# One normalisation for all phases of a transformer pair, with FFN weights fetched during attention

**Profile.** One profiled execution on the slowest core, in us unless ns is written; L12 is line 12 of the kernel. 1 busy time (PEld: TensorE's weight loads), 2 busy tenths in 40 slices (PEclk: granted clock), 3 DMA queues, 4 the chain that ended last, 5 costly groups with the idle time before them and its releaser, 6 DMA issues. The chain is left out here.

```text
span 2145.4 us, 31134 instructions
## 1 busy us (share of the span) xinstructions
PE 1908.7 (89%) x13120; PEld 1006.2 (47%) x13120; DVE 916.3 (43%) x1948; ACT 816.4 (38%) x1473; POOL 162.4 (8%) x157
## 2 busy tenths in 40 slices
PE   0499999999999969999959999999999997899997
PEld 0244444444444435556534444444444443466564
DVE  4456346446444333542433633542551551442332
ACT  2146336435435522222313543553453452322221
POOL 1400000000000002110040000000010000210100
PEclk9999999999999989999979999999999998999999
DMA  3200000000000044000010000000000002510000
GB/s 106 86 1 1 1 1 2 1 1 1 1 1 1 1 99 141 19 1 0 1 30 1 1 1 1 1 1 1 1 1 1 1 2 43 145 31 1 20 20 20
DMA packets 48794, 42.36 MB, mean 20 GB/s; under 512 B 16944, under 2 KB 37424, under 8 KB 48304
## 3 DMA queue, kind: packets, MB, share of 16 engines
q1 hardware_dynamic: 40720, 35.47, 5.6%
q10 hardware_dynamic: 7936, 4.91, 1.1%
HBM read 35.31 MB, written 5.06 MB: 19 GB/s over the span
## 5 line engine op out<-in xcount | busy, mean ns | idle before, releaser
L902 DVE TENSOR_REDUCE qp<-banks 128x1 f32<-128x512 f32 (+3 forms) x1024 | 442.2, 484 | 475.3 <-PE banks L637 475.1
L791 ACT ACTIVATE probs<-banks 128x512 f32<-128x512 f32 (+1 forms) x768 | 362.2, 523 | 296.6 <-PE banks L645 296.5
L645 PE MATMUL banks<-q,k_t 32*128 32x512 f32 (+3 forms) x2048 | 383.3, 469 | 0.0
L637 PE MATMUL banks<-k_t,q 31*128 31x512 f32 (+3 forms) x2048 | 383.3, 469 | 0.0
L1196 PE MATMUL banks<-fx_hi,gu 128*128 128x512 f16 (+1 forms) x704 | 268.5, 381 | 2.9 <-ACT hid L1276 2.9
L1196 PE MATMUL banks<-fx_lo,gu 128*128 128x512 f16 (+1 forms) x704 | 266.8, 379 | 0.0
L613 PE MATMUL banks<-tri,ident_b 128*128 128x128 bf16 (+1 forms) x768 | 185.7, 246 | 27.2 <-DVE qp L902 26.7
L637 PEld LDWEIGHTS banks<-k_t,q 31*128 31x128 f32 x2048 | 167.9, 184 | 84.6 <-issue 29.4
L613 PEld LDWEIGHTS banks<-tri,ident_b 128*128 128x128 bf16 x768 | 73.1, 96 | 271.1 <-DVE qp L902 126.5
L621 PE MATMUL banks<-tri_t,ident_b 128*128 128x128 bf16 (+1 forms) x768 | 178.7, 238 | 0.3 <-ACT probs L791 0.3
L1367 DVE SCALAR_TENSOR_TENSOR hid<-banks,scale_gu,hid 128x512 f32<-128x512 f32 (+1 forms) x88 | 65.9, 749 | 259.6 <-PE banks L1202 252.1
(11 more groups left out here) (158 smaller groups left out, 2187.4 us busy)
## 6 DMA issues: line engine op xcount, KB each, us to landing
w_room<-in_gate_q_t SPq DMA_DIRECT2D x20, 256.0 KB, 3.0
w_room<-in_up_q_t SPq DMA_DIRECT2D x20, 256.0 KB, 3.5
w_room<-in_down_q_t SPq DMA_DIRECT2D x20, 256.0 KB, 4.8
out<-x SPq DMA_DIRECT2D x4, 1024.0 KB, 4.3
x<-in_Wqkv_t SPq DMA_DIRECT2D x4, 768.0 KB, 7.0
x<-in_x SPq DMA_DIRECT2D x1, 3072.0 KB, 11.7
w_room<-gate_up_b_parts ACTq DMA_DIRECT2D x8, 352.0 KB, 9.2
x<-in_x SPq DMA_DIRECT2D x1, 1024.0 KB, 12.4
```

Of the source, the lines that this page charges most:

```text
L637: t = pe.matmul(dst[:, o:o + w], q1[r:r + ROWS_S, n % 2, i * P:(i + 1) * P], k_t[r:r + ROWS_S, n % 3, 0:w], start=False, stop=last, skip_g ...
L645: t = pe.matmul(dst[:, o:o + w], k_t[r:r + ROWS_T, n % 3, j * P:(j + 1) * P], q2[r:r + ROWS_T, n % 2, S - w:S], start=False, stop=last, sk ...
L791: act.activation(probs[:, (b * PAIRS + p) % 3, h, o:o + w], room(("T", b, head_unit(p, part, h)))[:, 0:w], ACT.Exp).then_inc(p_ready, 1)
L902: t = dve.tensor_reduce(qp[:, i, 2 * p + h, NEG_MAX:NEG_MAX + 1], src[:, o:o + w], AX.X, ALU.max, negate=True)
```

**Old kernel.**

| engine | busy | share |
|---|---|---|
| TensorE (PE) | 1908.7 us | 89% |
| VectorE (DVE) | 916.3 us | 43% |
| ScalarE (ACT) | 816.4 us | 38% |
| GpSimd (POOL) | 162.4 us | 8% |

**Reference program.**

```python
# B, S, D = 4, 512, 512; 32 heads of 16; FFN width 1376; low rank 32
x = x + attn_a(layernorm(x))   # clipped qkv, layernorm of q and k, ALiBi, causal softmax, Wout
x = x + ffn(layernorm(x))
x = x + attn_b(layernorm(x))   # biases, causal softmax, Wo
x = x + ffn(layernorm(x))      # the same FFN weights again
# ffn: qlinear(silu(qlinear(x, gate)) * qlinear(x, up), down)
# qlinear(x): x @ ((q - 7.5) * scale * 0.005).T + 0.02 * (x @ A @ B)
```

**Patch.** The normalised tiles, the weight buffers and their semaphores now live through the whole program, and normalisations are counted through (`q`, 0 to 15). The last batch of each phase but the last normalises and transposes batch 0 for the next phase. Attention keeps `kp`, `tmp` and `q1` in memory that is also the FFN's weight buffer: when the last k has been transposed and the values are ready, the first two weight chunks are loaded there, and after the last scores the FFN's small tables. Attention clears only the padding columns; in attention A the reciprocal root goes ahead of that. In the FFN the rounding of the low-rank down weights moves behind the first silu. The last batch is stored in four parts. Q0 and has_next stand for the count and for there being a next batch or phase.

```diff
-            def __init__(self, xn, x_hi, x_lo, stats):
-                self.xn, self.x_hi, self.x_lo = xn, x_hi, x_lo
+            def __init__(self):
+                self.xn = sb("xn", [P, NT, D], F32)
+                self.x_hi = sb("x_hi", [P, NK, S], F16)
+                self.x_lo = sb("x_lo", [P, NK, S], F16)
...
+            def rows(self, q, i):
+                return x[:, bass.ds((q % B * NT + i) * D, D)]
...
+        norm = Norm()
+        x_hi, x_lo = norm.x_hi, norm.x_lo
+        wide = sb("wide", [P, NK * 3 * D], F32)
+        scaled_out = sb("scaled_out", [P, 2, D], F32)
+        sd = sb("sd", [P, D], F32)
+        FFN_RING = 2
+        w_ring = wide[:, 0:FFN_RING * 3 * S].bitcast(I32).rearrange("p (r w n) -> p r w n", r=FFN_RING, w=3)
+        b_raw = wide[:, FFN_RING * 3 * S:FFN_RING * 3 * S + 2 * IP].rearrange("p (g n) -> p g n", g=2)
+        ad_raw = scaled_out[:, 0, 0:NC * RANK].rearrange("p (c r) -> p c r", c=NC)
+        bd_raw = scaled_out[:, 1, :]
...
+        def load_chunk(sp, c):
+            r, w = c % FFN_RING, chunk_width(c)
+            for g, name in enumerate(("gate_q_t", "up_q_t")):
+                sp.dma_start(w_ring[:, r, g, :].rearrange("p (k n) -> p k n", k=NK)[:, :, 0:w],
+                             rows(a[name])[:, :, c * P:c * P + w]).then_inc(q_in[r], 16)
+            sp.dma_start(w_ring[0:w, r, 2, :], a["down_q_t"][c * P:c * P + w, :]).then_inc(q_in[r], 16)
+
+        def load_ffn_tables(sp):
+            for rs, part in ((0, 0), (1, 1), (2, 0), (3, 0)):
+                sp.dma_start(b_raw[rs * RANK:(rs + 1) * RANK].rearrange("r g n -> r (g n)"), gu_b_dram[part])\
+                    .then_inc(b_in, 16)
+            whole = I_FFN // P
+            sp.dma_start(ad_raw[:, 0:whole, :], a["down_A"][0:whole * P, :].rearrange("(c p) r -> p c r", p=P))\
+                .then_inc(ad_in, 16)
+            sp.dma_start(ad_raw[0:I_FFN - whole * P, whole, :], a["down_A"][whole * P:I_FFN, :]).then_inc(ad_in, 16)
+            sp.dma_start(sd[:], bcast(a["down_scale"])).then_inc(sd_in, 16)
+            for rs, part in ((0, 0), (1, 1), (2, 0), (3, 0)):
+                sp.dma_start(bd_raw[rs * RANK:(rs + 1) * RANK, :], down_b_dram[part]).then_inc(bd_in, 16)
...
-            norm = Norm(xn, x_hi, x_lo, stats)
+            kp = wide[:, 0:NT * H * HW].rearrange("p (i h d) -> p i h d", i=NT, h=H)
+            tmp = wide[:, NT * H * HW:NT * H * HW + 4 * D].rearrange("p (u d) -> p u d", u=4)
+            q1 = scaled_out
+            Q0 = 2 * B if is_b else 0
...
+                    sp.wait_ge(k_turned, B * QUADS)
+                    sp.wait_ge(v_ready, B * NT)
+                    for c in range(FFN_RING):
+                        load_chunk(sp, c)
+                    sp.wait_ge(s_ready, B * PAIRS * 6)
+                    load_ffn_tables(sp)
...
-                        if 12 <= s < 16 and b + 1 < B:
+                        if 12 <= s < 16 and b < B:
                             take_turn(("norm", b + 1, s - 12))
-                            norm.turn(pe, b + 1, s - 12, TURN_BANK)
+                            norm.turn(pe, Q0 + b + 1, s - 12, TURN_BANK)
...
-                    for k in range(NK):
-                        norm.turn(pe, 0, k, bank[2 + k])
+                    if not is_b:
+                        for k in range(NK):
+                            norm.turn(pe, 0, k, bank[2 + k])
...
-                                else:
-                                    act.wait_ge(zeroed, 2)
...
-                        if b + 1 < B:
+                        if b < B:
+                            if s == 6 and b == B - 1:
+                                dve.wait_ge(x_added, NT)
                             if 6 <= s < 6 + NT:
-                                norm.take_stats(dve, b + 1, s - 6)
+                                norm.take_stats(dve, Q0 + b + 1, s - 6)
                             if s == 9:
-                                norm.aggregate(dve, b + 1)
+                                norm.aggregate(dve, Q0 + b + 1)
                             if s == 11:
                                 for i in range(NT):
-                                    norm.scale(dve, b + 1, i)
+                                    norm.scale(dve, Q0 + b + 1, i)
                             if 12 <= s < 16:
-                                norm.low(dve, b + 1, s - 12, TURN_BANK)
+                                norm.low(dve, Q0 + b + 1, s - 12, TURN_BANK)
...
-                    norm.normalise(dve, 0)
-                    for k in range(NK):
-                        norm.low(dve, 0, k, bank[2 + k])
+                    if not is_b:
+                        norm.normalise(dve, 0)
+                        for k in range(NK):
+                            norm.low(dve, 0, k, bank[2 + k])
                     dve.wait_ge(tables_in, 64 * len(tables))
                     if not is_b:
                         dve.tensor_scalar(gains[:, 0, :], gains[:, 0, :], HD ** -0.5, None, ALU.mult)
                     dve.tensor_scalar(gains[:, 2, :], gains[:, 2, :], HD ** -0.5, None, ALU.mult).then_inc(tables_ready, 2)
                     dve.wait_ge(rows_in, 16 * len(broadcasts))
-                    dve.wait_ge(zeroed, 3)
...
-                    pool.wait_ge(tables_zeroed, 1)
-                    pool.memset(kp[:], 0.0).then_inc(zeroed, 1)
-                    pool.memset(qp[:], 0.0).then_inc(zeroed, 1)
-                    pool.memset(v_aug[:], 0.0).then_inc(zeroed, 1)
-                    pool.wait_ge(zeroed, 3)
+                    if not is_b:
+                        norm.invert(pool, 0)
+                    pool.memset(kp[:, :, :, FIRST + HD:NEG_MAX], 0.0).then_inc(columns_set, 1)
+                    pool.memset(kp[:, :, :, NEG_MAX], 1.0).then_inc(columns_set, 1)
+                    pool.memset(qp[:, :, :, FIRST + HD:HW], 0.0).then_inc(columns_set, 1)
+                    pool.memset(v_aug[:, :, :, HD + 1:HW], 0.0).then_inc(columns_set, 1)
                     pool.memset(v_aug[:, :, :, HD], 1.0).then_inc(columns_set, 1)
-                    pool.memset(kp[:, :, :, NEG_MAX], 1.0).then_inc(columns_set, 1)
...
-                    for k in range(NK):
-                        turn(0, k)
...
+            def has_next(b):
+                return b + 1 < B or not last_layer
...
-                        for b in range(B):
+                        for b in range(B - 1):
                             sp.wait_ge(x_added, b * NT + NT)
                             sp.dma_start(out_v[:, b * NT:(b + 1) * NT, :], x_v[:, b * NT:(b + 1) * NT, :])\
                                 .then_inc(stored, 16)
-                        sp.wait_ge(stored, 16 * B)
+                        for n in range((B - 1) * NT, B * NT):
+                            sp.wait_ge(x_added, n + 1)
+                            sp.dma_start(out_v[:, n, :], x_v[:, n, :]).then_inc(stored, 16)
+                        sp.wait_ge(stored, 16 * (B - 1 + NT))
...
+                            if b == 0 and c == 0:
+                                copy_low_ad()
+                            if b == 0 and c == 1:
+                                copy_low_bd()
...
+                            if b == 0 and c == 0:
+                                low_ad_rest()
...
-                            if c == 1 and b + 1 < B:
-                                norm.normalise(dve, b + 1)
+                            if c == 1 and has_next(b):
+                                if b == B - 1:
+                                    dve.wait_ge(x_added, NT)
+                                norm.normalise(dve, Q0 + b + 1)
```

More of the change, by code:

```diff
@@ L317, in aggregate @@
-            def aggregate(self, dve, b):
-                hold(dve, self.stats, b * NT + NT)
+                self.stats = sem_all("bn_stats")
+                self.aggr = sem_all("bn_aggr")
+                self.eps = sem_all("eps_added")
+                self.inv = sem_all("rstd_ready")
+                self.xn_ready = sem_all("xn_ready")
+                self.turned = sem_all("xn_turned")
+                self.hi_done = sem_all("x_hi_done")
+                self.lo_done = sem_all("x_lo_done")
@@ L319, in aggregate, with take_stats @@
+            def rows(self, q, i):
+                return x[:, bass.ds((q % B * NT + i) * D, D)]
+            def take_stats(self, dve, q, i):
+                dve.bn_stats(self.raw[:, i, :], self.rows(q, i)).then_inc(self.stats, 1)
+            def aggregate(self, dve, q):
+                hold(dve, self.stats, q * NT + NT)
                 for i in range(NT):
                     dve.bn_aggr(self.mv[:, i, :], self.raw[:, i, :]).then_inc(self.aggr, 1)
-                dve.wait_ge(self.aggr, b * NT + NT)
+                dve.wait_ge(self.aggr, q * NT + NT)
@@ L322, in aggregate, with scale @@
                 dve.tensor_scalar(self.var, self.mv[:, :, 1], EPS, None, ALU.add).then_inc(self.eps, 1)
-            def scale(self, dve, b, i):
+            def scale(self, dve, q, i):
                 if i == 0:
```

(127 more changed lines are left out.)

88 lines of the change are left out of this document (30 added, 58 removed).

**Outcome.** Change in run time: -2.6%.

The changed kernel takes 2089.24 us (median of 4 runs, 2088.0 to 2092.43), the kernel before beside it 2147.58 us. The ratio is 0.9735, 95% interval 0.9719 to 0.975: 2.65% faster. The span fell from 2145.4 to 2086.8 us.

What follows compares the result with a forecast made beforehand. TensorE was taken as the limit over almost the whole span, except where a phase had ended and the next lacked normalised input. 11 + 11 + 18.5 + 10.5 + 1 = 52 us off 2146.9 gave 2094 us, range 2083 to 2104.

Steps and rivals of the forecast that it cites:

- FFN to attention B: Joint from FFN to attention: 27.1 us gap, root queued behind GpSimd's clearing; 21 us go, less 2.7 for transposes: 18.5 us.
- the start: Head of the first phase: variance ready at 64.79, root starts at 76.80, 12 us of clearing; 10.5 us counted as gain.
- The joints to the FFN: Attention to FFN, two joints: gaps of 19.0 and 18.8 us without normalised input; net gain 11 us at each.
- The gap itself: Each attention-to-FFN joint: of 19.0 us between products, 2 us stay for the barrier, so 17 come back.
- The moved preparation: Last attention batch: 16 transposes cost 2.7 us, and the turning bank perhaps 2 us more.
- rounding the low-rank down weights: First FFN batch, between the first silu and the first contraction: charged at 2 us.
- 1 us of clock: Stretches at the attention-to-FFN joints: their clock (0.63, 0.57) gives back perhaps 1 us.
- late landing of the rest of x: Start: the rest of x may land a little after its first use, so 10.5 us are counted of 12.
- The end: End of the kernel: stores by row tile gain 1 us.
- The way to the other side: Late table loads or cast order delay first FFN chunks, last attention batch slows equally: about 2148 us; slower: chance 0.03.

**Why the prediction was right in the total, and where its steps failed.**

**The main cause is idle time of TensorE at the heads of phases.** A phase used to begin by normalising its first batch and, in the FFN, fetching its first weights; both are now ready when the second and later phases begin. In the first phase the reciprocal root no longer queues behind GpSimd's clearing. At the two joints from attention to FFN, 19.0 and 18.8 us passed without a product, only with the 16 transposes of x, and now 1.4 us; at the joint from FFN to attention B it was 27.1 us and is now 5.2; at the start the first projection comes 7.9 us sooner. TensorE's busy time hardly moved (1908.7 to 1905.9 us), so faster and slower running of its products nets no more than 2.8 of the 58.6 us.

**That the total came so close is partly luck.** The forecast was 52 us (its terms add up to 51.8 with 18.3 us, and not 18.5, at the FFN's end, and 52 off 2146.9 is 2094.9). The joints to the FFN gave 9.4 us more than forecast; the start gave 2.6 less, and about 3 us were lost where nothing had been forecast. Without these two losses the time would have been 2083 to 2084 us, at the lower end of the range (an estimate from these differences).

**The joints to the FFN: the gap was rightly read, and the sum was too small.** The prediction counted 11 us net at each. Measured from the start of the attention's last batch to the FFN's second batch it was 16.3 and 15.1 us. The gap itself gave 17.6 and 17.4 us, near the 17 forecast. The moved preparation was forecast at 4.7 us; the attention's last batches grew by 6.4 and 3.4 us, and in two of the experiments, at a granted clock of 0.99 in that batch, it took 116.98 us, 4.8 more than before. The terms that failed are those of the FFN's first batch, which was to take 1 us longer: 2 us for rounding the low-rank down weights there, less 1 us of clock. It became 5.2 and 1.0 us shorter. The wait before the first contraction, where the rounding stands, went from 0.25 to 0.72 us only, a wait of 1.5 us for the first silu is gone, and the granted clock of that batch rose from 0.96 and 0.97 to 1.00 and 0.98. The moved rounding had no run of its own.

**What the prediction took as one wait was two.** It priced the gap as the wait for normalised x. With the normalisation moved and the weights still fetched at the FFN's head, TensorE stood 10.96 us for the first cast, and the stretch took 213.5 and 212.6 us against 213.7 and 213.1 before: no gain worth the name. With the fetch moved and the normalisation left, it took 206.4 and 205.1: about half. Only both together give 197.3 and 198.1. The price came out near the truth because the change takes both away. The profile before showed the second chain one step further back: the last four transposes waited 5.84 us for the low part of x, which VectorE formed behind a cast that had itself waited 7.63 us for the first weights.

**FFN to attention B: 18.5 us forecast, 19.9 measured.** The gap gave 21.9 us, and the moved work made the FFN's last batch 2.1 us longer. The reading of the gap as a root behind the clearing holds in part: with the first batch normalised at that head again but its root ahead of the clearing, the joint took 17.1 us, so 10.0 us of the 27.1 were the order on GpSimd and 12.0 the normalisation itself.

**The start: 10.5 us forecast, 7.9 measured, and the reason given was wrong.** The prediction took 1.5 us off the 12 for the late landing of the rest of x. What took 4.7 us was GpSimd's clearing beside VectorE's scaling: four scalings took 6.68 us. With the clearing put after them and the loads left as they were, they took 1.91 us, the first projection started at 72.4 and not 77.1 us, and the kernel took 2083.05 us (ratio to before 0.9708). With whole tiles cleared beside them they took 12.68 us and the projection started at 82.9. The Trainium skill, SBUF — State Buffer, section "Who interferes with whom", says of GpSimd and a VectorE instruction in a 2-port mode that whoever issues first holds the shared ports and "the other **fully blocks**". The trace agrees that the later one blocks: one scaling, issued 0.07 us behind the first of three clearings, took 10.62 us, over all three (64.99 to 75.40 us) and not over one alone; which mode the scaling ran in no run here shows. The kernel before had the same sign: VectorE's last small operation on the variance (128x4) took 0.71 us at both attention heads, where it ended with GpSimd's clearing of the k tile, and 0.17 us in its other 14 places.

**The end: 1 us forecast, 2.2 measured.** From GpSimd's last additions to the end of the span it took 9.97 us with one store of 1024 KB and 7.77 with four stores by row tile. The stores had no run of their own.

**The way to the other side did not come.** The prediction feared that small tables landing late or the new order of casts would hold up the first FFN chunks, and that the attention's last batch would slow by what the joints gave. That batch grew by 6.4 and 3.4 us, the joints gave over 17 each. The tables, issued from 726.9 us on behind the last scores, landed in time: the first gate product follows the low-rank products with no wait.

**What to carry to other kernels.**

The wait that a profile names at a gap is the one that ended last; ask what the next one would be, and what the engine named was itself waiting for. Here removing the named chain alone (the normalisation) won 4.9 us at the head of the FFN, hardly more than the moved work cost (4.8), since a fetch of about the same length stood beside it. A phase's first input and first weights can be prepared in the last batch of the phase before, whose price here was 2 to 6 us for 17 or more. Where GpSimd clears memory beside a VectorE operation on the path, order the clearing behind it.

**What the runs showed of the hardware beyond that.**

Equal stretches of one kernel differ by the granted clock. In the changed kernel three stretches between the same two transposes of attention A (stretch, length, busy times, then granted clock, DMA share and GB/s):

```profile
360.19:368.34 8.15, 6.84 (x64) 3.60 (x65) 4.01 (x9) 4.57 (x9) 0.00 (x0) 1.00 0.01 2
530.23:541.20 10.97, 9.67 (x65) 5.15 (x65) 4.00 (x9) 4.68 (x9) 0.00 (x0) 0.69 0.01 1
703.07:712.68 9.61, 8.31 (x64) 4.29 (x65) 4.01 (x9) 4.69 (x9) 0.00 (x0) 0.82 0.24 66
```

The same work took 8.15, 10.97 and 9.61 us at mean clocks of 1.00, 0.69 and 0.82. TensorE's products are the same in all three. In all three TensorE has just waited 1.30 us for the turning bank; in the slow two its products became slow right behind that wait or 0.7 us later (at 532.29 and 705.84 us), in the first they did not, so this wait alone does not decide it. Such dips of 1.4 or 2.8 us fall in other batches in other runs: from the second batch's last output product to the fourth batch's first projection, which holds the slowest of the three, it took 80.75 us here and 77.9 in four of the five experiments. What sets them off stays open. The one of 2.8 us makes up most of the 3.4 us that the table puts under "all else", the one of 1.4 us is part of the growth of attention A's last batch, and such dips are why effects below 5 us were read from a stretch and not from the total.
